# Gate and up spline coefficients made in the first recurrence, first features and turns made in the last one

**Trace summary.** The page is one execution under the profiler, slowest core; times in us unless marked ns, Lnnn a source line. Parts: engine busy times, 40 slices in busy tenths (PEclk is TensorE's granted clock), DMA queues, the critical chain, the costliest instruction groups (busy, mean ns, idle before and its releaser), DMA issues. The chain is left out here.

```text
span 925.9 us, 15437 instructions
## 1 busy us (share of the span) xinstructions
PE 787.9 (85%) x5688; PEld 457.1 (49%) x5688; DVE 590.1 (64%) x1404; ACT 471.8 (51%) x1078; POOL 362.4 (39%) x386
## 2 busy tenths in 40 slices
PE   2979138899987999997999997984378999999998
PEld 1455026665745675645775745751133444444443
DVE  4798965757895878794778895662475444444410
ACT  3666513655685664676665686661463333333300
POOL 3376840455686355676455674123300000000000
PEclk9989668989998999898999899997689999999999
DMA  6501120133003023003023001018923223221111
GB/s 192 188 13 46 50 65 8 27 95 99 1 1 124 10 92 91 1 0 123 10 92 92 1 0 33 9 46 262 235 77 96 69 69 111 71 70 44 35 46 45
DMA packets 59936, 63.49 MB, mean 69 GB/s; under 512 B 30391, under 2 KB 45100, under 8 KB 59862
## 3 DMA queue, kind: packets, MB, share of 16 engines
q1 hardware_dynamic: 53094, 45.46, 17.1%
q0 software_dynamic: 4224, 13.37, 4.8%
q10 hardware_dynamic: 2544, 3.68, 1.1%
HBM read 34.45 MB, written 20.25 MB: 59 GB/s over the span
## 5 line engine op out<-in xcount | busy, mean ns | idle before, releaser
L1988 DVE TENSOR_TENSOR hh<-sg,pu 128x512 f32<-128x512 f32 x64 | 43.9, 686 | 96.5 <-ACT sg L1940 80.1
L1812 POOL DMA_DIRECT2D yr<-y_attn x16 | 8.8, 553 | 239.2 <-DMA out<-yr 239.2
L1940 ACT ACTIVATE sg<-pg 128x512 f32<-128x512 f32 x64 | 38.0, 594 | 75.9 <-PE pg L1868 75.9
L571 PE MATMUL bank<-x_hi,w_hi 128*128 128x512 f16 x192 | 74.6, 388 | 2.1 <-DVE x_lo L910 1.5
L571 PE MATMUL bank<-x_lo,w_hi 128*128 128x512 f16 x192 | 74.5, 388 | 0.0
L571 PE MATMUL bank<-x_hi,w_lo 128*128 128x512 f16 x192 | 74.4, 388 | 0.0
L1926 ACT ACTIVATE f_hi<-pf 128x512 f16<-128x512 f32 x32 | 18.8, 594 | 75.7 <-PE pf L1844 67.9
L953 DVE SCALAR_TENSOR_TENSOR cv<-raw,taps,cv 128x512 f32<-128x512 f32 x72 | 53.5, 808 | 0.0
L571 PE MATMUL bank<-w_hi,x_hi 128*128 128x384 f16 x128 | 46.8, 365 | 7.8 <-ACT V L1307 7.5
L1503 POOL TENSOR_TENSOR rn<-t,mhalf 128x6 f32<-128x6 f32 x16 | 22.8, 1422 | 69.7 <-DVE t L1116 69.7
L1880 PE MATMUL pd<-dw,it 128*128 128x512 f16 x128 | 49.2, 385 | 0.0
(11 more groups left out here) (270 smaller groups left out, 2233.5 us busy)
## 6 DMA issues: line engine op xcount, KB each, us to landing
xb<-in_x SPq DMA_DIRECT2D x4, 1024.0 KB
xr<-in_x SPq DMA_DIRECT2D x16, 256.0 KB, 2.7
y_attn<-xr SPq DMA_DIRECT2D x16, 256.0 KB, 2.0
down_rows<-inv SPq DMA_DIRECT2D x8, 512.0 KB, 5.3
f<-f_hi SPq DMA_DIRECT2D x32, 128.0 KB
f<-f_lo SPq DMA_DIRECT2D x32, 128.0 KB
yr<-y_attn POOLq DMA_DIRECT2D x16, 256.0 KB, 2.9
out<-yr SPq DMA_DIRECT2D x16, 256.0 KB, 3.2
```

Source lines behind the costliest of these rows:

```text
L571: ins = nc.tensor.matmul(out, a, b, start=first and i == 0, stop=last and i == 2)
L1940: sc.activation(sg[:, i % 2, :], pg[i % 2][:], ACT.Silu, scale=1.0 / W_SCALE).then_inc(sg_ready, 1)
L1988: v.tensor_tensor(hh[:, i % 2, :], sg[:, i % 2, :], pu[i % 2][:], ALU.mult).then_inc(h_ready, 1)
```

**Starting point.**

| what | value |
|---|---|
| time, median of 3 runs | 931.0 us (927.65 to 932.39) |
| profiled execution: its own time | 927.45 us |
| its span | 925.9 us |
| granted TensorE clock, mean | 0.928 of full speed |
| TensorE busy | 787.9 us (85%) |
| VectorE busy | 590.1 us (64%) |
| ScalarE busy | 471.8 us (51%) |
| GpSimd busy | 362.4 us (39%) |

**Computes.**

```python
def reference(...):
    x = L0_attn_hidden_states
    xn = _layernorm(x, axis=-1)
    x = x + _L0_attn_ref(xn, ...) + _L0_ffn_ref(xn, gate_cp, up_cp, down_cp)
    return x

def _L0_attn_ref(hidden_states, ...):      # 6 heads, DK 64, DV 128, chunks of tokens in order
    q, k, v = (silu of a causal convolution, 4 taps, of hidden_states @ Wq, @ Wk, @ Wv)
    beta = jax.nn.sigmoid(hidden_states @ Wb)
    g = -jnp.exp(A_log) * jax.nn.softplus(hidden_states @ Wa + dt_bias)
    # for each token: S = S * exp(g); delta = (v - k S) * beta; S = S + k delta; out = q S
    o = gated_delta_rule(q, k, v, g, beta)
    o = o * jax.lax.rsqrt(jnp.mean(o * o, -1, keepdims=True) + EPS) * norm_weight
    o = o * jax.nn.silu(gate)
    return o.reshape(b, t, VALUE_DIM) @ Wo

def spline_reconstruct(control_points, out_size, in_size):
    ...
    w = 0.5 * (2.0 * p1 + (p2 - p0) * f + (2.0 * p0 - 5.0 * p1 + 4.0 * p2 - p3) * f2 + (3.0 * p1 - p0 - 3.0 * p2 + p3) * f3)
    return w.reshape(out_size, in_size)

def _L0_ffn_ref(hidden_states, gate_cp, up_cp, down_cp):   # 512 -> 2048 -> 512
    gate = jnp.einsum('bsh,ih->bsi', hidden_states, spline_reconstruct(gate_cp, 2048, 512))
    up = jnp.einsum('bsh,ih->bsi', hidden_states, spline_reconstruct(up_cp, 2048, 512))
    inter = jax.nn.silu(gate) * up
    return jnp.einsum('bsi,hi->bsh', inter, spline_reconstruct(down_cp, 512, 2048))
```

**Change tried.** Gate and up coefficients (two splines, 256 elements for each operation) are made in the first recurrence instead of ahead of the first inversion, where only the down spline (128 elements) stays. The store of the rows and the gathers move with them: four gathers to the end of the first recurrence, the rest one by one into the second stage, the last four each behind the landing of the one before. Basis, x, w, raw, cv and f now lie in memory that both parts share (`Zone`, `Opening`), and the eight features, four turns and their moves of the first stage of the second part run in the last recurrence and its tail. The gathers of the down rows in the second part keep two under way at a time.

```diff
+class Cubics:
+    ...
+    def slopes(self, dve):
+        ...
+        link(dve, v.tensor_tensor(t1, p1, p2, ALU.subtract))
+        link(dve, v.tensor_tensor(t2, p3, p0, ALU.subtract))
+        link(dve, v.tensor_scalar(t2, t2, 0.5, None, ALU.mult))
+        link(dve, stt(out=c3, in0=t1, scalar=1.5, in1=t2, op0=ALU.mult, op1=ALU.add))
+
+        ...
+    def shifted(self, dve):
+        ...
-        for m in range(3):
-            sp.dma_start(self.ctrl[:, m, :, :], scr.ctrl[m].rearrange("k (q r) -> q k r", r=NCR)).then_inc(self.ctrl_in, 16)
+        sp.dma_start(self.ctrl[:, 0, :, :], scr.ctrl[2].rearrange("k (q r) -> q k r", r=NCR)).then_inc(self.ctrl_in, 16)
 ...
-        sp.dma_start(self.scr.rows.rearrange("(q i) n -> q (i n)", q=128), self.rows).then_inc(self.coef_out, 16)
 ...
-        p0, p1, p2, p3 = (ctrl[:, :, k:k + 2, :] for k in range(4))
-        u = self.frac.unsqueeze(1).broadcast_to([128, 3, 2, NCR])
-        ...
+        dve.wait_ge(self.ctrl_in, 16)
+        self.cubics.slopes(dve)
+        self.cubics.shifted(dve)
 ...
                 if c >= 2 and s.idx() == nst - 1:
                     pe.wait_ge(downs.picked, NCH * s.idx() + c)
+                if c == NCH - 1 and s.idx() == nst - 1:
+                    pe.wait_ge(start.feat_lo, 2)
 ...
             for c in range(NCH):
                 recur(b, c)
+                if c == 2:
+                    pe.wait_ge(downs.picked, NCH * b.idx() + 3)
+                    start.features(pe, s0, 0, bank[0])
+                    start.features(pe, s0, 1, bank[1])
+            pe.wait_ge(downs.picked, NCH * b.idx() + NCH)
+            start.features(pe, s0, 2, bank[0])
+            start.features(pe, s0, 3, bank[1])
+            ready(pe, ("dS", NCH - 1), b)
+            start.turn(pe, 0, bank[4], P.ident)
             project_out(b, NCH - 2)
             transpose_out(b, NCH - 1)
+            start.features(pe, s0, 4, bank[0])
+            ready(pe, ("AU", NCH - 1, 0), b)
+            start.turn(pe, 1, bank[5], P.ident)
             ready(pe, ("WO", NCH - 2), b)
             project_out(b, NCH - 1)
+            start.features(pe, s0, 5, bank[1])
+            ready(pe, ("AU", NCH - 1, 1), b)
+            start.turn(pe, 2, bank[6], P.ident)
+            start.features(pe, s0, 6, bank[0])
+            pe.wait_ge(start.turned_hi, 2)
+            pe.wait_ge(start.turned_lo, 2)
+            start.turn(pe, 3, bank[4], P.ident)
+            start.features(pe, s0, 7, bank[1])
 
 ...
                 outputs(b, c)
+                if b.first() and c == 0:
+                    dve.wait_ge(samples.ctrl_in, 48)
+                    samples.cubics.slopes(dve)
+                if b.first() and c == 1:
+                    samples.cubics.shifted(dve)
 
             def outputs_end(b):
                 mean_squares(b, NCH - 1)
+                start.feature_lo(dve, s0, 2, bank[0])
                 gated(b, NCH - 1)
+                start.feature_lo(dve, s0, 3, bank[1])
                 residual(b, NCH - 2)
+                start.turned_low(dve, 0, bank[4])
                 og_part(b, NCH - 1)
+                start.feature_lo(dve, s0, 4, bank[0])
+                start.turned_low(dve, 1, bank[5])
+                residual(b, NCH - 1)
+                start.feature_lo(dve, s0, 5, bank[1])
+                start.turned_low(dve, 2, bank[6])
+                start.feature_lo(dve, s0, 6, bank[0])
+                start.turned_low(dve, 3, bank[4])
+                start.feature_lo(dve, s0, 7, bank[1])
 
             b = At(None, nst - 1)
             for c in range(NCH):
                 recur(b, c)
+                if c == 2:
+                    start.feature_lo(dve, s0, 0, bank[0])
+                    start.feature_lo(dve, s0, 1, bank[1])
             outputs_end(b)
-            residual(b, NCH - 1)
 ...
+                if n == 0 and s.idx() == 1:
+                    act.wait_ge(samples.rows_out, 16)
 ...
+            start.feature_hi(act, s0, 2, bank[0])
+            start.feature_hi(act, s0, 3, bank[1])
+            start.turned_high(act, 0, bank[4])
             outputs_end(b)
+            ...
 ...
                         square(s, n - 2)
+                    if s.idx() == 1:
+                        samples.gather(pool, range(4 + n, 5 + n))
 ...
                 for c in range(2, NCH):
+                    if s.idx() == 1:
+                        samples.gather(pool, range(8 + c, 9 + c))
                     masked_g(s, c)
 ...
                 pool.wait_ge(a_masked, s.val(NCH, NCH))
+                if s.idx() == 1:
+                    samples.landed(pool, range(8, 12))
                 pool.wait_ge(t32_step, s.val(T32_STEPS, T32_STEPS))
                 ...
                     pool.wait_ge(w_placed, s.val(NSUB, n + 1))
+                if s.idx() == 1:
+                    samples.gather(pool, range(12, IB), paced=True)
+                    samples.landed(pool, range(12, IB))
 
             def beside(b, c):
 ...
                 if b.first():
-                    samples.gather(pool, c)
+                    if c == NCH - 1:
+                        samples.gather(pool, range(1, 3))
                 elif b.idx() < nst - 1:
                     samples.batch(pool, b.idx() - 1, c)
 
 ...
                     norm_scale(b, c)
+                if r == 0:
+                    samples.gather(pool, range(0, 1))
                 spill(s)
                 beside(b, NCH - 1)
                 norm_scale(b, NCH - 1)
                 pool.wait_ge(og_ready, b.val(NCH, NCH))
                 downs.low(pool, NCH * b.idx() + NCH - 1)
+                if r == 0:
+                    samples.gather(pool, range(3, 4))
                 local(s)
             ...
                 sp.wait_ge(t32_step, b.val(T32_STEPS, 3))
                 for c in range(2):
                     downs.load(sp, NCH * b.idx() + c)
-                if r >= 1:
-                    sp.wait_ge(silu_done, b.val(NBLK, NBLK))
+                if r == 1:
+                    samples.group(sp, range(12, IB))
+                sp.wait_ge(silu_done, b.val(NBLK, NBLK))
+                if r == 0:
+                    samples.load_control(sp)
+                else:
                     samples.load_rows(sp, r - 1)
-                for c in range(NCH):
-                    if r == 0:
-                        samples.group(sp, c)
-                    if c < 2:
-                        downs.load(sp, NCH * b.idx() + 2 + c)
+                for c in range(2):
+                    downs.load(sp, NCH * b.idx() + 2 + c)
+                if r == 0:
+                    samples.store_rows(sp)
                 for c in range(NCH - 2):
                     store_y(b, c)
                     load_residual(b, c + 2)
+                if r == 0:
+                    samples.group(sp, range(0, 4))
                 downs.store(sp, b.idx())
                 if r >= 1:
                     samples.keep(sp, r - 1)
                 store_y(b, NCH - 2)
                 load_residual(s, 0)
+                if r == 0:
+                    samples.group(sp, range(4, 12))
                 store_y(b, NCH - 1)
                 load_residual(s, 1)
             b = At(None, nst - 1)
             ...
                 downs.load(sp, NCH * b.idx() + c)
             for c in range(2, NCH):
                 downs.load(sp, NCH * b.idx() + c)
-            for c in range(NCH - 2):
-                store_y(b, c)
-                load_residual(b, c + 2)
+            filled(sp, ("gate", NCH - 1, 1), b)
+            start.load_basis(sp)
+            sp.wait_ge(spilled, 32 * nst)
+            start.load_x(sp, s0)
+            sp.wait_ge(samples.kept, 32)
+            start.load_features(sp)
+            store_y(b, 0)
+            load_residual(b, 2)
+            start.move(sp, s0, 0)
+            start.move(sp, s0, 1)
+            store_y(b, 1)
+            load_residual(b, 3)
             downs.store(sp, b.idx())
+            start.move(sp, s0, 2)
+            start.move(sp, s0, 3)
             store_y(b, NCH - 2)
+            start.move(sp, s0, 4)
             store_y(b, NCH - 1)
+            for n in range(5, NP):
+                start.move(sp, s0, n)
             for i in range(2):
                 sp.wait_ge(y_out[i], 16 * NCH // 2 * nst)
-            sp.wait_ge(samples.kept, 32)
             sp.wait_ge(downs.down_stored, 32 * nst)
-            sp.wait_ge(spilled, 32 * nst)
 ...
-            load_x(At(None, 0))
-            for m in range(2):
-                sp.dma_start(cf[:, m].rearrange("p c f -> p (c f)"), scr.cf[m]).then_inc(features_in, 16)
-            for n in range(NP):
-                move(At(None, 0), n)
-            load_x(At(None, 1))
 ...
+                if g >= 2:
+                    pool.wait_ge(down_in[g % 2], 16 * (g // 2))
+                gather(dw[:, g].rearrange("p a n -> p (a n)"), g, scr.down, down_in[g % 2])
 ...
-            s0 = At(None, 0)
-            for n in range(NP):
-                features(s0, n)
```

(195 more changed lines are left out.)

256 lines of the change are left out of this document (91 added, 165 removed).

**Outcome.** New time over old: 0.9699, so faster.

The changed kernel takes 900.54 us (median of 4 runs, 892.51 to 905.13), the kernel before 930.68 us (median of 4). The ratio is 0.9699, 95% interval 0.965 to 0.9748. The forecast was 913 us with a range of 901 to 925: right in direction, 12 us short in size, and half a microsecond past the range's edge.

A forecast was written before the change was run, and what follows sets the result against it. The prediction saw four places, each with another limit: VectorE's chain, VectorE between chunks, GpSimd's queue, and the handover's loads, features and moves. Sum: -13 + 3 + 8 - 17 + 1 = -18 us from 931, so 913 us, range 901 to 925.

The forecast's parts named there:

- the handover: Last residual to first gate product, 37 us before: -17 us for steps moved earlier, +1 us for gathers; -16 us.
- the coefficients: Gate and up coefficients moved out of the start: -13, +3 and +8 us at three places, -2 us in all.
- The features, turns and moves in the last recurrence: Last recurrence's tail: VectorE still needs about 13 us there, gate products start near 650 instead of 666.84 us; -17 us.
- the down gathers beside the products: Start of the second part: down-row gathers run beside the first gate products; +1 us.
- The first inversion: VectorE's coefficient chain ahead of the inversion falls to 11 us, inversion starts about 14 us earlier, GpSimd has little slack; -13 us.
- The first recurrence: 21 operations over 256 elements return on VectorE, 9 us partly in idle time, and most gathers leave; +3 us.
- The second stage: Coefficient gathers enter GpSimd's queue: +6 us in the second recurrence and +2 us inside the local part.
- the gathers between the halos: Second stage's local part: gathers in GpSimd's queue there cost +2 us.
- GpSimd late in the second recurrence: Paced gathers, grouping, row load and sampling batch delay GpSimd, which supplies the layer norm's scale to VectorE; +6 us.
- The other side: Paced gathers hold GpSimd 20 us in second recurrence, last recurrence's queues cancel the gain there: 938 us; slower 0.05.

**Why the prediction was right in direction and short in size.**

The main cause of the gain is the handover, the way from the first part to the second. With it alone the kernel took 907.6 us against 925.0, by the ratio of the runs 1.7% (1.1 to 2.3%) less; with the coefficients alone it took 924.2 against 928.7, 0.8% (0.4 to 1.1%) less; together 3.0% (2.5 to 3.5%). The forecast had -16 us for the handover and -2 for the coefficients; the traces have -21 and -4.5.

**The features, turns and moves in the last recurrence.** The forecast was -17 us, from VectorE's work in the tail, and +1 for the down gathers beside the products. In the traces the way from the last right sides to the first gate-up product fell from 61.0 to 36.9 us, the last chunk grew by 3.1, the second part did not grow: -21 us. The step was right, and its two terms were under-sized by 5 us together. The forecast left some 20 us between the last residual and the first product, 13 of them work on VectorE and then the last moves; measured were 10.3 us, while the stretch ahead, from the third right sides to the last residual, grew by 5.9 (32.6 to 38.5 us): part of the work fell into idle time of the tail.

The change has two parts here, and the forecast priced the second at +1 us: work moved forward, and the 16 down gathers held to two at a time. Holding them in the kernel before, with TensorE's wait for their rows split to match, took the time from 928.7 to 923.2 us and the way to the first product from 61.0 to 55.5. Letting them loose in the changed kernel left that way at 36.9 us and made the second part 217.2 us long instead of 208.0; the kernel took 906.2 us instead of 900.5, by intervals that overlap. So some 5 of the 21 us are a stall that a burst of gathers had caused, beyond its bytes. I had named only DMA engines shared with the moves.

**The first inversion.** The forecast was a chain of 11 us instead of 25, of which 1 us would be lost to GpSimd: -13. (It counted 24 operations in the old chain; the timeline has 22 from 75.53 to 100.58 us.) The inversion started 17.8 us earlier (three traces on each side), and the first solve behind it became 7.5 us shorter, which the sum did not have. The chain took 8.9 us. It was shorter than forecast since its later operations had been slowed besides being long: over 384 elements several took 1.4 to 2.2 us beside GpSimd's operations, while the same kind took 0.56 where GpSimd stood idle; over 128 elements nearly all took 0.29. The solve was shorter since four coefficient gathers no longer ran in it: with only those held back in the kernel before, it fell from 28.6 to 24.5 us. The rest is TensorE's clock, which stayed at full through the later steps of the solve in the changed kernel's trace, and fell to half in the kernel with the gathers held back. The changed kernel's own code took 24.5 us there in another trace, of the run with four copies moved, where the clock fell too. So about half of the solve's gain hangs on the clock, which differed between traces of the same code.

The Trainium skill, page "Runtime: NRT & Kernel Launch", section "Instruction fetch mechanics", says that each engine fetches its instructions in blocks of 16 KiB over a DMA queue of its own and that the cost is mostly hidden. The profile agrees on the block in one of its two instruction queues: 45 packets of 0.74 MB in all are 16.4 KB each; the other has 29 of 8.3 KB. It doesn't show the stalls to be such fetches. One instruction packet stands inside the burst of the first solve, where TensorE stood, but none is recorded from 644 to 684 us in the kernel before, where ScalarE stood for up to 5.1 us, and none from 628 to 676 us in the changed kernel with all gathers at once, where ScalarE and VectorE stood. That bursts of gathers cause the stalls is shown by three changes, each with its trace: the first four held back, the down gathers in pairs, and in the changed kernel all at once. By what way they do so stays open.

**The first recurrence.** The forecast was 9 us of VectorE, part of it in idle time, less most gathers: +3. It was +8.6. The size of the work was right, 9.8 us, but almost none was hidden: the operations stand between one chunk's outputs and the next chunk's right sides. VectorE in the changed kernel:

```profile
138.97 0.18 DVE L226 TENSOR_SCALAR cv<-cv 128x64 f32<-128x64 f32 x1
...
142.60 0.42 DVE L237 SCALAR_TENSOR_TENSOR inv<-cv,inv 128x256 f32<-128x256 f32 x1
143.06 1.65 DVE L1123 SCALAR_TENSOR_TENSOR BA<-bank,ngam,V 128x128 f32<-128x128 f32 x6
...
152.86 0.42 DVE L245 TENSOR_TENSOR inv<-inv,cv 128x256 f32<-128x256 f32 x1
...
158.54 1.64 DVE L1123 SCALAR_TENSOR_TENSOR BA<-bank,ngam,V 128x128 f32<-128x128 f32 x6
```

The first ten take 4.1 us, and the distance between first and second right sides grew from 8.6 to 12.7. (In this one trace the stretch grew by 6.5 us, in the two others by 9 to 10.) This step failed: idle time was read as a share of the stretch, where it should have been looked for at that spot.

**The second stage.** The forecast was +8 us: 2 for the gathers between the halos, 6 for GpSimd late in the second recurrence. The traces have +12.2: 7.0 ahead of the second inversion, 3.6 in its solve, 1.6 in the recurrence. So the total was off by 4 us and the parts were wrong. The paced gathers cost little; in the changed kernel's trace the layer norm's scale waited only for VectorE. What cost was one wait: the ninth gather needs a copy of the fifth piece out of its buffer, and that copy stood in SyncE's queue behind a store of y. GpSimd stood for 4.73 us, and VectorE behind it:

```profile
207.89 0.47 DVE L982 TENSOR_SCALAR cv<-raw,taps 128x512 f32<-128x512 f32 x1
213.81 1.24 DVE L982 TENSOR_SCALAR cv<-raw,taps 128x512 f32<-128x512 f32 x1 [5.44 <-POOL halo L1575]
```

With the copies of four pieces put ahead of that store, the stretch ahead of the second inversion fell from 66.1 us or more to 62.0 us; the kernel took 899.3 us, which its spread can't tell from 900.5. The 2.5 us that stay are near the 2 forecast. Why the solve lost 3.6 us was not tried by itself: the old traces there range from 22.5 to 25.0 us and the new ones from 25.5 to 29.3, but with the four copies ahead it took 24.2 us beside the same gathers. The clock goes with it: at 0.50 from 292 to 302 us in the trace with 29.3 us, at 1.00 from 280 to 294 in the one with 24.2.

**The other side.** The forecast named GpSimd held for 20 us in the second recurrence and queues that return the handover's gain, 938 us. Neither happened: the second recurrence grew by 1.6 us, and all four kernels with the new handover kept the way to the first product at 35 to 37 us.

Summed by stages from the three traces on each side, the coefficients bring -25.3 and give back +20.8, and the handover brings -21: -26 us with the small rest. Measured were -30 by the medians and -28 (23 to 33) by the ratio. That the coefficients' total came out near the forecast, -4.5 against -2, is luck: they brought 12 us more than forecast and took back 10 more.

**What to carry to other kernels.**

Work moved off one engine's critical stretch is free only if the idle time stands at the spot where it lands, so look for it between the two operations it will come between; here 10 us of vector work cost 8.6. Try indirect gathers a few at a time: here a burst of 4 or 16 cost some 4 to 6 us beyond its bytes, on whichever engine stood on the path. Before adding up idle times of several engines, see whether they are one chain; here 10.0, 7.8 and 6.9 us of idle were worth 5.5. When a producer waits for a buffer, follow the copy that frees it into its own queue and see what stands ahead of it there.

**What the runs showed of the hardware that I had not expected.**

- Beside bursts of indirect DMAs other engines stood with nothing left to wait for. TensorE stood four times, for 0.24 to 1.18 us, within 24 products that have no wait between them (136 to 139 us in the kernel before); ScalarE began an operation 4.2 us after its queue had passed the wait ahead of it (654.0 and 658.18 us); with all gathers at once in the changed kernel ScalarE and VectorE stood so between 653 and 665 us. Where the down gathers went in pairs (the kernel before with pairs at 626 to 662 us, the changed kernel at 640 to 672 us) no matmul and no operation of VectorE or ScalarE had more than 0.6 us of idle time put down to "issue" or "remote".
- The same instructions ran at two speeds. In the later steps of the first solve the clock stayed at 1.00 in the changed kernel and fell to 0.50 for some 12 us in two other kernels, without a gather there; the solve took 20.5 us with the one and 24.5 us with the other.
- The runs of the four kernels with the new coefficients spread by 5 to 13 us (19 in one with its two slowest), and their traces differ up to the last recurrence by 11.3 us between two of the same code. One trace is a poor base for an account of 5 us.
